# A four-layer graph network on one core: semaphores cleared beside gathers instead of behind a barrier at each stage's end, last tiles split between two engines and stored in pairs, and a reordered attention stage

## The chip, the cores and the metric

One core of one Trainium2 chip. The metric is the time of the device in microseconds (us), the median of several runs. Everything below that is read from a trace comes from one profiled execution of the kernel.

## The reference

Node features `x` are 50000 x 256 in float32, and 50000 edges run from `src` to `dst` (sorted by `dst`). Four residual layers follow each other, each closed by a layer norm over the 256 features:

```python
x = _layernorm(x + gin(x, src, dst))      # segment_sum(x[dst], src) + x, then two dense products
x = _layernorm(x + gcn(x, edges))         # two convolutions: (h @ W)[src] summed by dst, scaled by degrees
x = _layernorm(x + hops(x, src, dst, w))  # x, A x, A(A x) side by side, times a 768 x 256 matrix
x = _layernorm(x + gat(x, edges))         # softmax over 4 heads, heads of xt[dst] mixed
```

with, for the last one:

```python
xt = jnp.matmul(x, weight).reshape(-1, heads, out_ch)
alpha = jax.nn.softmax(jax.nn.leaky_relu(alpha_l + alpha_r, 0.01), axis=1)
tmp = jnp.einsum('nh,nhd->nd', alpha[:n], xt[col[:n]])
```

## The kernel before

The nodes, and the edges too, lie as 128 partitions x 392 columns. A column of 128 rows is a tile; 8 tiles make a group (`G`), so each stage has 49 groups (`NG`), and every tile has a ring of 4 group buffers (`R`). The program is a row of stages, each one a block: all engines leave it together, at a barrier. In order they are

- `constants`: index patterns, and three loads of edge arrays (source, target, weight), nine DMAs on the SP queue;
- the source sort: a sorting network on VectorE (DVE), beside which ScalarE (ACT) and TensorE (PE) already count source nodes (168 tiles). Then the sorted words go to memory and come back, and VectorE makes the table of row numbers (`src_other`), the "same key" flags and the fix-up row from them;
- `gin_e`, `gin_n`, `gcn_e`, `gcn_n`, `gcn_e`, `gcn_n`: for each convolution an edge stage (rows gathered by edge and summed in running fashion) and a node stage (one gathered row per node, added, transposed, multiplied, normed, stored);
- two hop stages (`hop_phase`), the node stage `hop_n`, and `gat`.

In every stage GpSimd (POOL) issues one indirect DMA per tile: `gather`, 128 rows of 1 KB. `gat` has two per tile, the features (`gat_A`) and four scores (`gat_L`). That makes 11 x 392 = 4312 gathers. Each engine has its own instruction queue and runs it in order; the engines wait for each other by semaphores. A gather for tile n waits only until the tile 32 before it has been used. A load of group g waits for group g-4.

**Ends of stages.** Each stage takes its semaphores from `semaphores(nc, ctx, name)`. When the stage's context closes, `give_back` clears them on GpSimd and puts a second all-engine barrier behind the clear, on top of the one at the block's end:

```python
    def give_back():
        nc.clear_and_free_semaphores(taken)
        nc.all_engine_barrier(sem_only=True)
```

There are 16 such places: constants, sort, `gin_e`, weight preparation, the two sets held by the sorts (all three behind `gin_e`), the nine further stages, and the weight sort.

**Last groups.** In node stages VectorE adds and measures (`residual`, `measure`), ScalarE takes the root (`roots`, L1622), VectorE makes scale and shift (`finish`), and ScalarE norms tile by tile (`norm`, L1615), 15 tiles behind. A group is stored in one DMA of 1 MB when all its 8 tiles are normed. `gcn_n` in its first form has no norm: ScalarE's `rectify` writes the tiles. In an edge or hop stage one more row, the sum of runs that cross partitions, is added at the end by an indirect DMA with accumulation (the fix, L1068 and L1261): it waits until all stores have landed (`wrote`), and the block ends when it has landed itself.

**Per-group factors.** In `node_phase` VectorE copies 128x8 factors at the head of each group (`copy_factors`, L1672 and L1673): one copy in `gin` and in the first `gcn_n`, two in the second.

**`gat_phase`.** TensorE: wait for the rows of a pair of tiles, turn tile t (L2032), multiply tile t-1 (L2021). ScalarE: copy the turned tile (L2072), keep the product of tile t-2 (L2049), at t = 2 the root of the group two before (L2053), at t = 3 the exponential of the group before (L2057), each with a table load, and one norm (L2063). VectorE runs group by group: `finish` of the group two before, then `attend` of the group before (scores, exponentials, products, a reduction of 3.6 us, the addition, statistics). SP loads and stores; a store of `out` is three DMAs (112, 15 and 1 partitions).

Of the kernel before, what the change touches and what calls it, by code (L numbers as in the profile page):

```python
# [18 lines left out]
F32 = mybir.dt.float32  # L19
# [7 lines left out]
P = 128  # L27
D = 256
# [6 lines left out]
HALF = 4  # L35
EPS = 1e-5
# [65 lines left out]
def semaphores(nc, ctx, name):  # L102


    taken = []

    def sem(n):
        taken.append(nc.alloc_semaphore(f"{name}_{n}"))
        return taken[-1]

    def give_back():
        nc.clear_and_free_semaphores(taken)
        nc.all_engine_barrier(sem_only=True)  # L113

    ctx.callback(give_back)
    return sem

# [30 lines left out]
class Core:  # L148


    def __init__(self, nc, s, ctx):
        self.nc, self.s, self.ctx = nc, s, ctx
        T = s.T
# [18 lines left out]
def constants(nc, c, runs, tables, edges):  # L172
# [3 lines left out]
    with ExitStack() as ctx:  # L176
        sem = semaphores(nc, ctx, "consts")
# [9 lines left out]
        padded, link = sem("padded"), sem("const_link")  # L187
        loaded = sem("edges_loaded")
# [3 lines left out]
        def _(e):  # L192
            e.iota(edges["key"][:, 0:T], pattern=[[1, T]], base=0, channel_multiplier=T).then_inc(padded, 1)
# [17 lines left out]
        def _(e):  # L211
# [7 lines left out]
            e.memset(edges["other"][:, 0:T], 0).then_inc(padded, 1)  # L219
            e.memset(edges["weight"][:, :], 0.0).then_inc(padded, 1)  # L220
# [22 lines left out]
            e.tensor_copy(c.identh[:, :], c.ident[:, :])  # L243

        @block.sync
        def _(e):
            cut = (P - 1) * T
            e.wait_ge(padded, 3)
            for src, dst in ((edges["key_dram"], edges["key"]), (edges["other_dram"], edges["other"]),
                             (edges["weight_dram"], edges["weight"])):  # L250
                body = src[0:cut].rearrange("(p t) -> p t", t=T)
                e.dma_start(dst[0:112, 0:T], body[0:112, :]).then_inc(loaded, 16)
                e.dma_start(dst[112:127, 0:T], body[112:127, :]).then_inc(loaded, 16)
                e.dma_start(dst[127:128, 0:s.last], src[cut:s.N].rearrange("(a t) -> a t", a=1)
                            ).then_inc(loaded, 16)
                if dst is edges["key"]:
                    e.wait_ge(zeroed, 1)
                    e.dma_start(runs[s.NP:s.NP + P, :], c.zero_rows[:, :]).then_inc(zero_put, 16)
            e.wait_ge(loaded, 16 * 9)
            e.wait_ge(zero_put, 16)  # L260

# [138 lines left out]
class WeightSort:  # L400
# [4 lines left out]
    def __init__(self, nc, c, edges, weight, moved, ctx):  # L405

        self.c, self.edges, self.weight, self.moved = c, edges, weight, moved
        sem = semaphores(nc, ctx, "weights")
# [39 lines left out]
class SourceSort:  # L448
# [3 lines left out]
    def __init__(self, nc, c, tabs, edges, sorted_dram, ctx):  # L452
# [3 lines left out]
        self.sem = sem = semaphores(nc, ctx, "src")  # L456
# [15 lines left out]
        self.link = sem("ends_link")  # L472
        self.counted_beside = self.s.full // R * R + R
# [63 lines left out]

    def sort(self):
# [3 lines left out]
        with ExitStack() as ctx:  # L542
            sem = semaphores(nc, ctx, "network")

            def sb(n, shape, dt):
# [3 lines left out]
            word = sb("word", [P, W], F32)  # L549
            network = Network(nc, c, "sort", sem, ctx, word)  # L550
            code, eq = sb("code", [P, T], F32), sb("eq", [P, T], F32)
            first_key, last_key, length = sb("first_key", [P, 1], F32), sb("last_key", [P, 1], F32), sb("length", [P, 1], F32)
            row_ps = ctx.enter_context(nc.psum_tensor("network_row", [P, 512], F32))
            link, in_order, stored, loaded, keys, row = (
                sem("links"), sem("in_order"), sem("stored"), sem("loaded"), sem("keys"), sem("row"))
            ordered = sb("ordered", [P, T], F32)
            with nc.Block(no_gpsimd_drain=True) as block:
                @block.vector
                def _(e):
# [25 lines left out]
                    e.wait_ge(loaded, 16)  # L585
                    parts = ordered[:, :].bitcast(U16).rearrange("p (t two) -> p t two", two=2)
# [439 lines left out]
def edge_phase(nc, c, name, table, tabs, runs, beside=None, prepare=None, beside_of=None, counts=None, sorter=None,  # L1026
# [6 lines left out]
    with ExitStack() as ctx:  # L1033
# [22 lines left out]
        with nc.Block(no_gpsimd_drain=True) as block:  # L1056
# [91 lines left out]
            def _(e):  # L1148
                if beside:
                    beside.split_sync(e, split_sems, *beside_of)  # L1150
# [1105 lines left out]
```

## Time and profile before

| | us |
|---|---|
| median of 3 runs (5846.28 to 5864.44) | 5850.39 |
| profiled execution, its own time | 5854.49 |
| its span, first to last instruction | 5852.8 |
| gathers of `gin_e` (first to last start) | 156.1 to 658.0 |
| `gin_n` | 681.1 to 1183.8 |
| both `gcn_e` | from 1211.0, last 2737.0 |
| `hop_e`, first and second | 3307.2 to 3796.3, 3818.1 to 4307.1 |
| `hop_n` | 4327.7 to 4816.7 |
| `gat` | 4835.2 to 5813.3 |

How to read it: 1.7 us of the execution's time lie outside the span. The table gives when GpSimd started the first and the last gather of a stage; what lies between the last of one and the first of the next is the stage's end and the next one's beginning. POOL is GpSimd, DVE VectorE, ACT ScalarE, PE TensorE matmul, SP the sync engine; "q" behind a name is its queue.

### The profile page before, as it was taken

Reading aid. Unit: us, or ns where it says so; the run is one execution under the profiler, and the core shown is the slowest. Engines: PE = TensorE matmul, PEld = TensorE weight load, DVE = VectorE, ACT = ScalarE, POOL = GpSimd, SP = SyncE. Lnnn points to the kernel's source line nnn. Section 1 sums busy time; section 2 is a strip of 40 time slices with the busy share of each in tenths; the row PEclk is TensorE's granted clock in tenths of the full one; section 3 lists DMA queues with packets and bytes.
Section 4 is the critical chain, followed back from the end, with each engine's and each line's share of the span. In section 5 each row is a group of like instructions: output and inputs, shape, how many; then the busy total and the mean of one; then the engine's idle time right before and its main releaser. Section 6 shows DMA issues by size and latency. Waiting matters only on the chain. (4 is left out here: it accounts for less than half of the span.)

```text
span 5852.8 us, 89655 instructions
## 1 busy us (share of the span) xinstructions
PE 3756.8 (64%) x17737; PEld 2746.5 (47%) x17737; DVE 4081.3 (70%) x11994; ACT 3263.4 (56%) x8400; POOL 4180.9 (71%) x4331
## 2 busy tenths in 40 slices
PE   5664499910018882001888799979989985666664
PEld 1110287710017772000666577767767774444443
DVE  9777699967753335776999766656666665766766
ACT  9783276633235553322666665556657674556555
POOL 0777677767777776777777677767767777777775
PEclk9755699965559996555999999999999997888887
DMA  0666699956668885666999799888879984545544
GB/s 5 199 210 203 204 307 306 306 190 205 209 217 305 312 307 202 203 203 238 328 347 345 279 318 317 314 298 318 316 267 319 317 310 142 164 154 156 166 154 133
DMA packets 387704, 1432.78 MB, mean 245 GB/s; under 512 B 100152, under 2 KB 157028, under 8 KB 281300
## 3 DMA queue, kind: packets, MB, share of 16 engines
q1 hardware_dynamic: 179060, 883.50, 41.8%
q0 software_dynamic: 201424, 496.26, 28.0%
q10 hardware_dynamic: 7056, 51.38, 2.2%
q14 instruction: 129, 1.06, 0.1%
q8 instruction: 35, 0.57, 0.0%
HBM read 881.97 MB, written 569.72 MB: 248 GB/s over the span
## 5 line engine op out<-in xcount | busy, mean ns | idle before, releaser
L137 POOL DMA_INDIRECT gcn_e_rows<-z,dst_other x784 | 761.3, 971 | 278.3 <-issue 223.6
L1310 PE MATMUL hop_e_out_ps<-w_hop,hop_e_hT 128*128 128x260 f32 x3136 | 832.1, 388 | 0.0
L1594 PE MATMUL gcn_n_out_ps<-w_gcn,gcn_n_hT 128*128 128x256 f32 x3136 | 812.8, 382 | 0.0
L1127 ACT ACTIVATE gcn_e_run<-gcn_e_run_ps 128x256 f32<-128x256 f32 x784 | 300.9, 384 | 719.3 <-DVE gcn_e_run_ps L1100 688.8
L1194 PE MATMUL gcn_e_carry<-gcn_e_run,dst_fix 128*128 128x256 f32 x4 | 2.4, 715 | 1028.7 <-ACT gcn_e_run L1127 1028.7
L137 POOL DMA_INDIRECT gin_e_rows<-in_x,src_other x392 | 383.8, 979 | 271.4 <-POOLq L113 152.3
L1310 PEld LDWEIGHTS hop_e_out_ps<-w_hop,hop_e_hT 128*128 128x128 f32 x3136 | 538.4, 192 | 64.9 <-ACT hop_e_hT L1342 8.7
L1100 DVE SCALAR_TENSOR_TENSOR gcn_e_run_ps<-gcn_e_run_ps,gcn_e_flag,gcn_e_rows 128x256 f32<-128x256 f32 x784 | 386.4, 493 | 253.1 <-DMA gcn_e_rows<-z,dst_other 216.6
L1594 PEld LDWEIGHTS gcn_n_out_ps<-w_gcn,gcn_n_hT 128*128 128x128 f32 x3136 | 538.8, 192 | 41.7
L2021 PE MATMUL gat_out_ps<-w_gat,gat_hT 128*128 128x260 f32 x1568 | 532.1, 473 | 3.8 <-ACT gat_XT L2049 3.6
L1642 ACT ACTIVATE gcn_n_hT<-gcn_n_hT_ps 128x256 f32<-128x256 f32 x784 | 301.1, 384 | 406.9 <-PE gcn_n_hT_ps L1581 398.7
L137 POOL DMA_INDIRECT gcn_n_A<-runs,dst_end x424 | 412.2, 972 | 136.5 <-issue 117.9
L1194 PEld LDWEIGHTS gcn_e_carry<-gcn_e_run,dst_fix 128*128 128x128 f32 x4 | 1.0, 312 | 1029.5 <-ACT gcn_e_run L1127 1029.5
L137 POOL DMA_INDIRECT gin_n_A<-runs,src_end x392 | 384.5, 981 | 131.8 <-issue 108.5
L137 POOL DMA_INDIRECT hop_e_rows<-x,src_other x392 | 370.8, 946 | 149.6 <-issue 105.1
L137 POOL DMA_INDIRECT gat_A<-x,edge_dst x392 | 370.7, 946 | 136.6 <-issue 118.5
L137 POOL DMA_INDIRECT hop_n_A<-hops,src_end x392 | 370.8, 946 | 123.3 <-issue 109.1
L137 POOL DMA_INDIRECT hop_e_rows<-runs,hop_index x392 | 370.8, 946 | 123.2 <-issue 111.2
L137 POOL DMA_INDIRECT gat_L<-scores,edge_src x392 | 369.9, 944 | 119.4 <-issue 119.4
L143 POOL DMA_INDIRECT gcn_n_A<-runs,dst_end x360 | 374.9, 1041 | 109.7 <-issue 105.2
L2032 PE MATMUL gat_hT_ps<-ident,gat_A 128*128 128x128 f32 x784 | 195.9, 340 | 382.6 <-DMA gat_L<-scores,edge_src 382.5
L1594 PE MATMUL hop_n_out_ps<-w_hop_x,hop_n_hT 128*128 128x260 f32 x1568 | 418.0, 389 | 21.0 <-DVE hop_n_O L1706 16.6
(371 smaller groups left out, 11027.9 us busy)
## 6 DMA issues: line engine op xcount, KB each, us to landing
gcn_n_X<-z SPq DMA_DIRECT2D x98, 1024.0 KB
runs<-gcn_e_run SPq DMA_DIRECT2D x96, 1024.0 KB
x<-gcn_n_O SPq DMA_DIRECT2D x49, 1040.0 KB
hop<-hop_e_made SPq DMA_DIRECT2D x49, 1040.0 KB
hop_e_first_made<-hop SPq DMA_DIRECT2D x49, 1040.0 KB
hops<-hop_e_made SPq DMA_DIRECT2D x49, 1040.0 KB
hop_n_X<-x SPq DMA_DIRECT2D x49, 1040.0 KB
z<-gin_n_O ACTq DMA_DIRECT2D x49, 1024.0 KB
```

The source lines that it names most:

```text
L137: return e.indirect_dma_start(out=out, out_offset=None, in_=table, in_offset=bass.IndirectOffsetOnAxis(ap=index, axis=0))
L143: return e.indirect_dma_start(out=out, out_offset=None, in_=table, in_offset=bass.IndirectOffsetOnAxis(ap=index, axis=0), bounds_check=row ...
L1100: e.scalar_tensor_tensor(out=out, in0=before, scalar=flag[b][:, t:t + 1], in1=rows[b][:, t, :], op0=ALU.mult, op1=ALU.add).then_inc(summed, 1)
L1127: e.activation(run[b][:, t, :], run_ps[t % RUNS][:, 0:D], ACT.Copy).then_inc(copied, 1)
L1194: e.matmul(carry_ps[:, 0:D], tabs["fix"][:, :], run[(NG - 1) % R][:, G - 1, :], start=True, stop=True).then_inc(carried, 1)
L1310: last = e.matmul(out_ps[o][:, 0:WIDE], hT[t % RINGS][:, k, :], weight[:, k, :], start=(k == 0), stop=(k == KC - 1))
L1594: last = e.matmul(dst, hT[o][:, k, :], weight[:, k, :], start=(k == 0 and bias is None), stop=(k == KC - 1))
L1642: e.activation(hT[o][:, :, :], hT_ps[o][:, 0:KC, :], ACT.Copy).then_inc(copied, 1)
L2021: last = e.matmul(out_ps[t % 2][:, 0:WIDE], hT[t % 2][:, k, :], weight[:, k, :], start=(k == 0), stop=(k == KC - 1))
L2032: last = e.transpose(hT_ps[t % 2][:, k, :], A[b][:, t, k * P:(k + 1) * P], c.ident[:, :])
```

## The change

1. **Clears.** `semaphores` no longer clears. It puts the used semaphores into a list `past`, and `clear_past` clears the list on GpSimd without a barrier, in a later stage behind its last gather. Only behind `gat` does one barrier remain.
2. **Edges.** The source array is loaded by SP, the target array by ScalarE's queue; the weights are loaded in `gin_e`, by SP.
3. **Ordered tables.** Of the sort's end, the store of the sorted words stays; the load and the tables made from it (`tables_sync`, `tables_vector`, `tables_tensor`) move to the head of `gin_e`. The gathers wait until `src_other` is written.
4. **Last groups.** The last group of `gin`, `gcn_n`, `hop_n` and both outputs of the hop stages is stored in four pairs of tiles (`last_store`, `pairs`); in `gat` in two halves. The last group's norms are split: ScalarE tiles 0 to 3, VectorE tiles 4 to 7 (`SHARED = 4`, `normed_too`). In the first hop stage the fix waits only for the runs, not for `made`.
5. **Factors.** `copy_factors` moves from VectorE to ScalarE, to tile 6 of the group before.
6. **`gat`.** TensorE multiplies tile t-1 before it waits for the rows of tile t; ScalarE keeps tile t-1 before it copies tile t, and takes root and exponential both at t = 0; norms are 18 tiles behind, not 20.

The core of the diff:

```diff
-    def give_back():
-        nc.clear_and_free_semaphores(taken)
-        nc.all_engine_barrier(sem_only=True)
-    ctx.callback(give_back)
+    ctx.callback(past.extend, taken)
+def clear_past(nc, past):
+    nc.clear_and_free_semaphores(past)
+    past.clear()
...
             @block.gpsimd
             def _(e):
+                if counts:
+                    e.wait_ge(counts.others, 1)
                 for n in range(T):
...
+                clear_past(nc, c.past)
                 e.wait_ge(fix_sum, 1)
                 e.wait_ge(wrote, 1)
...
+                if first_hop:
+                    pairs(rows_of(runs), run[lb], summed, put_run[lb])
+                    all_landed(put_run)
+                    e.sem_inc(wrote, 1)
+                pairs(rows_of(out), made[lb], kept, put[lb])
+                all_landed(put)
+                if not first_hop:
+                    e.sem_inc(wrote, 1)
...
+        def last_store(e):
+            g, b = NG - 1, (NG - 1) % R
...
+            order = [(t, t < SHARED) for t in range(0, G, Q)]
+            if normed_out:
+                order = [(t, mine) for k in range(0, SHARED, Q) for t, mine in ((k, True), (SHARED + k, False))]
...
+                    for t in range(SHARED, G):
+                        e.tensor_scalar(O[b][:, t, 0:D], O[b][:, t, 0:D], scale[b][:, t:t + 1], shift[b][:, t:t + 1],
+                                        ALU.mult, ALU.add).then_inc(normed_too, 1)
...
                 def body(g, b):
-                    if summed_in:
-                        copy_factors(g, b)
...
+                        if summed_in and t == G - 2 and not (isinstance(g, int) and g == NG - 1):
+                            copy_factors(g + 1, (b + 1) % R)
...
                     for t in range(G):
                         n = g * G + t
+                        late = back(g, b, t, 1)
+                        if late is not None:
+                            product(*late)
                         wait_rows(e, got, g, b, t, 2)
...
                         last.then_inc(turned, 1)
-                        late = back(g, b, t, 1)
-                        if late is not None:
-                            product(*late)
```

Three places show what this does to the instruction queues. The first is GpSimd's queue from `gin_n` over the edge stage behind it; ISA rows are clears of semaphores and the releases of barriers. Before:

```order
L137 DMA gin_n_A<-runs,src_end 128x256 x392
L1521 UNCONDITIONAL_BRANCH
L112 ISA x2
L1057 UNCONDITIONAL_BRANCH
L137 DMA gcn_e_rows<-z,dst_other 128x256 x392
L1068 DMA runs<-gcn_e_fixed,dst_fix_row 50304x256
L1056 UNCONDITIONAL_BRANCH
L112 ISA x2
```

Changed:

```order
L142 DMA gin_n_A<-runs,src_end 128x256 x392
L120 ISA
L1604 UNCONDITIONAL_BRANCH
L1093 UNCONDITIONAL_BRANCH
L142 DMA gcn_e_rows<-z,dst_other 128x256 x392
L120 ISA
L1107 DMA runs<-gcn_e_fixed,dst_fix_row 50304x256
L1092 UNCONDITIONAL_BRANCH
```

The clear now stands in front of the branch that ends the block, and in front of the fix, and the barrier that stood with it is gone.

The second is VectorE's queue at the end of the sort; `network_` are the sort's own tiles. Before:

```order
L583 TENSOR_SCALAR src_differ<-src_differ 128x128
L587 CAST src_other<-network_ordered 128x392
L588 CAST network_code<-network_ordered 128x392
L589 COPY network_first_key<-network_code 128x1
L589 COPY network_last_key<-network_code 128x1
L591 MEMSET src_same 128x1
L592 TENSOR_TENSOR src_same<-network_code 128x391
L593 TENSOR_SCALAR network_eq<-network_code,network_first_key 128x392
L594 TENSOR_REDUCE network_length<-network_eq 128x1
```

Changed (the first row is still the sort's; the branches end its block and begin those behind it):

```order
L637 TENSOR_SCALAR src_differ<-src_differ 128x128
L611 UNCONDITIONAL_BRANCH
L1112 UNCONDITIONAL_BRANCH
L583 CAST src_other<-src_ordered 128x392
L584 CAST src_code<-src_ordered 128x392
L585 COPY src_first_key<-src_code 128x1
L585 COPY src_last_key<-src_code 128x1
L587 MEMSET src_same 128x1
L588 TENSOR_TENSOR src_same<-src_code 128x391
L589 TENSOR_SCALAR src_eq<-src_code,src_first_key 128x392
L590 TENSOR_REDUCE src_length<-src_eq 128x1
```

The same operations now stand behind the block's end, in `gin_e`, ahead of its first group.

The third is ScalarE's queue in `gat`. Before, tiles 2 and 3 of the last group:

```order
L2072 ACTIVATE gat_hT<-gat_hT_ps 128x256
L2049 ACTIVATE gat_XT<-gat_out_ps 128x260
L2053 ACT_TABLE_LOAD
L2053 ACTIVATE gat_small<-gat_small 128x8
L2063 ACTIVATE gat_O<-gat_O,gat_shift,gat_scale 128x256
L2072 ACTIVATE gat_hT<-gat_hT_ps 128x256
L2049 ACTIVATE gat_XT<-gat_out_ps 128x260
L2057 ACT_TABLE_LOAD
L2057 ACTIVATE gat_score<-gat_score 128x32
```

Changed, tile 0 of the last group:

```order
L2164 ACTIVATE gat_XT<-gat_out_ps 128x260
L2168 ACT_TABLE_LOAD
L2168 ACTIVATE gat_small<-gat_small 128x8
L2190 ACTIVATE gat_hT<-gat_hT_ps 128x256
L2172 ACT_TABLE_LOAD
L2172 ACTIVATE gat_score<-gat_score 128x32
L2178 ACTIVATE gat_O<-gat_O,gat_shift,gat_scale 128x256
```

The product of the tile before is kept first, and the root stands ahead of the copy of the turned tile.

## Rows read from the trace of the kernel before

**Rows 1.** The page: busy time of each engine, its share, instructions.

```profile
PE 3756.8 (64%) x17737; PEld 2746.5 (47%) x17737; DVE 4081.3 (70%) x11994; ACT 3263.4 (56%) x8400; POOL 4180.9 (71%) x4331
```

**Rows 2.** Groups by line, GpSimd: busy us, mean ns | idle before, releasers.

```profile
L137 POOL DMA_INDIRECT gin_n_A<-runs,src_end x392 | 384.5, 981 | 131.8 <-issue 108.5 <-POOLq L113 12.7 <-DVE gin_n_h L1685 10.7
...
L143 POOL DMA_INDIRECT gcn_n_A<-runs,dst_end x360 | 374.9, 1041 | 109.7 <-issue 105.2 <-DVE gcn_n_h L1688 4.6
L137 POOL DMA_INDIRECT hop_e_rows<-x,src_other x392 | 370.8, 946 | 149.6 <-issue 105.1 <-POOLq L113 30.4 <-DVE hop_e_run L1392 13.4
```

**Rows 3.** Timeline, `constants`: start, duration, instruction, [idle before, releaser].

```profile
5.12 0.22 DVE L243 CAST identh<-ident 128x128 f16<-128x128 f32 x1
...
5.68 0.25 SPq L254 DMA_DIRECT2D edge_weight<-in_edge_weight  x1
...
8.45 0.16 DVE L568 MEMSET network_word<- 128x120 f32 x1 [3.11 <-PEq L113]
```

**Rows 4.** Timeline, end of the sort.

```profile
148.85 0.36 SPq L607 DMA_DIRECT2D network_ordered<-sorted_src  x1
...
151.36 0.36 DVE L587 CAST src_other<-network_ordered 128x392 int32<-128x392 uint16 x1 [4.10 <-DMA network_ordered<-sorted_src]
...
153.42 0.51 PE L495 MATMUL src_hist<-src_step_lo,src_step_hi 128*128 128x392 f16 x1 [0.30 <-ACT src_step_lo L489]
...
156.09 1.42 POOL L137 DMA_INDIRECT gin_e_rows<-in_x,src_other  x1 [152.28 <-POOLq L113]
```

**Rows 5.** Timeline, first `gcn_e` to first `gcn_n`.

```profile
1717.86 1.62 POOL L1068 DMA_INDIRECT runs<-gcn_e_fixed,dst_fix_row  x1 [7.52 <-SPq L1174]
1722.74 2.04 SPq L1504 DMA_DIRECT2D gcn_n_X<-z  x4
```

**Rows 6.** Timeline, first VectorE instruction of `gin_n`.

```profile
680.40 2.60 DVE L1768 RECIPROCAL dinv<-degree 128x392 f32<-128x392 f32 x1 [6.82 <-PEq L113]
```

**Rows 7.** Timeline, end of `gin_n`.

```profile
1201.11 4.04 ACT L1615 ACTIVATE gin_n_O<-gin_n_O,gin_n_shift,gin_n_scale 128x256 f32<-128x256 f32 x8 [0.43 <-ACT gin_n_O L1615]
...
1210.43 0.27 DVE L1078 MEMSET gcn_e_run_ps<- 128x256 f32 x1 [10.09 <-PEq L113]
```

**Rows 8.** End of first `gcn_n`: timeline, DMA rate in 40 slices of 2229:2240.

```profile
2232.09 0.33 SPq L1519 DMA_DIRECT2D z<-gcn_n_O  x1
...
GB/s 0 0 0 0 0 0 0 0 0 0 0 0 0 0 477 477 447 417 387 238 417 477 477 0 0 0 0 0 0 0 0 0 0 0 0 0 0 45 164 253
...
2237.26 0.27 DVE L1078 MEMSET gcn_e_run_ps<- 128x256 f32 x1 [10.77 <-PEq L113]
```

**Rows 9.** End of first hop stage: timeline; a DMA's median us to landing.

```profile
3807.61 0.42 DVE L1406 COPY hop_e_fixed<-hop_e_carry 128x256 f32<-128x256 f32 x1
...
3812.36 1.62 POOL L1261 DMA_INDIRECT runs<-hop_e_fixed,src_fix_row  x1 [15.16 <-SPq L1300]
3817.41 0.33 SPq L1286 DMA_DIRECT2D hops<-bias_row  x1
...
runs<-hop_e_fixed,src_fix_row POOLq DMA_INDIRECT x1, 3.9
```

**Rows 10.** Instructions of tile `gat_out_ps`: ns min/median/max, first and last start.

```profile
L2021 PE MATMUL gat_out_ps<-w_gat,gat_hT x1568: 382/385/800, 4845.5 to 5823.7; 128*128 128x260 f32 x196
```

**Rows 11.** Timeline, end of `gat`.

```profile
5818.36 0.69 PE L2032 MATMUL gat_hT_ps<-ident,gat_A 128*128 128x128 f32 x2 [3.81 <-DMA gat_L<-scores,edge_src]
5818.84 1.94 PE L2021 MATMUL gat_out_ps<-w_gat,gat_hT 128*128 128x260 f32 x4
...
5824.12 0.39 ACT L2049 ACTIVATE gat_XT<-gat_out_ps 128x260 f32<-128x260 f32 x1 [0.76 <-PE gat_out_ps L2021]
...
5825.51 1.28 ACT L2053 ACT_TABLE_LOAD   x1
...
5842.51 4.04 ACT L2063 ACTIVATE gat_O<-gat_O,gat_shift,gat_scale 128x256 f32<-128x256 f32 x8 [0.47 <-DVE gat_shift L1443]
...
5847.41 1.06 SPq L1996 DMA_DIRECT2D spill<-gat_O  x1
```

## What the change should do

> **What bounds the kernel now.** I read the page's busy shares first. No engine is near full: VectorE 70%, GpSimd 71%, ScalarE less [rows 1]. So shares alone decide nothing, and the next view is what ended GpSimd's idle time, in the groups by line. Nearly all of it is "issue", that is, nothing the profile shows, and about 0.3 us for each gather [rows 2]. The table of stages gives the same pace from outside: 391 steps in the 489.1 us of the first hop stage are 1.251 us for each gather, of which 0.946 us are the gather itself [rows 2]. Hence 4312 gathers take 5390 us of 5852.8, and a bit more where the mean is higher: 981 ns in `gin_n` makes (981 - 946) x 392 = 13.7 us [rows 2]. The rest is what stands before the first gather, at 156.09 [rows 4], and between stages, where GpSimd has nothing to issue: 13 to 30 us from a stage's last gather to the next one's first. The change adds no gather and removes none. It works on the rests, so I sum them end by end. Work beside the gathers costs nothing as long as 20.0 us per group of 16 gathers (10.0 of 8) aren't exceeded, and returns nothing if it becomes shorter.
>
> **A barrier and a clear.** No row shows one alone. The fix of the first `gcn_e` is issued at 1717.86 [rows 5] and such a fix lands after 3.9 us [rows 9], at 1721.76. The next stage starts at 1722.74 [rows 5]. So the block's own barrier, the clear and the second barrier take 0.98 us together, and the last two, which go, I take as 0.4. Bounds: 0.3 (a clear and a barrier can't be much under a third) and 0.6. Behind `gin_e` four such places lie in 6.82 us of idle VectorE [rows 6], which would allow 1.7 each, but the test of `unsorted` and its jump lie there too, so this is a ceiling and not a price. 15 places go. Two are in the start, the other 13 save 13 x 0.4 = **5.2** (3.9 to 7.8). The clears themselves now stand behind a stage's last gather on GpSimd. Behind them is only the fix, which waits for `wrote` some 10 us longer, so they cost nothing.
>
> **Start.** `constants`: VectorE's last operation ends at 5.34, SP issues its last load until 5.93, and the next stage starts at 8.45 [rows 3]; the last load's landing is what ends it. With five loads fewer on SP the end moves to VectorE's (one memset later) and one barrier, some 5.95: **-2.5**. At the sort's end something speaks against the change. Now the table load is issued at 148.85, 2.5 us later the cast to `src_other` starts, and this and all behind it lie beside ScalarE's and TensorE's counting, whose last matmul ends at 153.93 [rows 4]. After the change the load stands behind the block's end: 153.93 + 0.4 (barrier) + 2.51 (load) + 0.36 (cast) + 0.15 (release) = 157.35, against 156.09: **+1.3**. VectorE's casts and comparisons then run beside the first gathers. The first gather takes 1.42 us even now, against the mean of 0.946 [rows 2, 4], and I give 0.3 for further stretched ones, at most one per operation. Start together: -2.5 + 1.3 + 0.3 = **-0.9** (-2.5 to +1.5).
>
> The Trainium skill ("SBUF — State Buffer", section "Who interferes with whom") says that a copy, a cast or a tensor_scalar in a two-port mode holds the port pair shared with GpSimd for the whole instruction, and that ScalarE never does. By that rule the moved casts hit the first gathers, and the factor copies that go to ScalarE free them; the second is rival D below.
>
> **Ends of node stages.** In `gin_n` ScalarE norms eight tiles in 4.04 us from 1201.11, the store of 1 MB goes out then, and the next stage begins at 1210.43 [rows 7], 5.28 us later. Two engines with four tiles each end after 2.02 us. The last pair is then 0.25 MB, where 1 MB flows from 2233.0 to 2235.6, the slices with over 200 GB/s [rows 8]: 2.6 us of data, so up to 2.0 less. Four issues of some 0.33 us [rows 8] go out in step with the norms and may end 1 us late. 2.0 + 2.0 - 1.0 = 3.0 (2.0 to 4.0). The same form ends `gcn_n`'s second and `hop_n`: 3 x 3.0 = **9.0**. The first `gcn_n` has no norm; only pairs help: three quarters of 2.6, **2.0** (1.0 to 2.3).
>
> **Hop stages.** The first: the fix's row is ready at 3808.03, but it is issued at 3812.36, since it waits for SP's last store, and the next stage begins 5.05 us later [rows 9]. Now it waits for the runs alone, stored in pairs. The runs' last pair should land about 0.4 us behind the row's being ready: **3.9** (1.9 to 4.3); then `made`'s stores are late next, which end inside the fix's 3.9 us. The second hop stage still waits for every store; only the pairs help, by the same data time: **1.7** (1.0 to 2.0).
>
> **`gat`'s end.** The last rows land at 5818.36; two turns, the products and the copies lie between this and the keep at 5824.12, then two norms and the root's table load at 5825.51 [rows 11]. In the new order it is turn, copy, product twice over: 2 x (0.69 + 0.38 + 1.94) = 6.0 us instead of 5.8, but the two norms stand behind the loads: +0.2 - 1.0 = -0.8 (the copy's 0.38 by the keep's 0.39, [rows 11]). Scale and shift are ready at 5842.5, the norms take 4.04, and SP issues three DMAs until 5848.47 [rows 11]. VectorE's half is ready after some 1 us, ScalarE's after 2; six issues in 3.8 us end at 5847.3, and the last large piece is half as large: 1.2 + 1.3 = 2.5. Together **3.3** (1.5 to 5.5).
>
> **Factor copies.** 49 + 49 + 98 = 196 copies of 128x8 leave VectorE. A gather held for a whole copy would lose at most 0.22 us, the cast of 128x128 [rows 3]: 43 us in all, or the whole excess of 13.7 in `gin_n` [rows 2]. But the two hop stages keep one flag copy of the same size per group, 98 in all, and their gathers have the lowest mean, 946 ns [rows 2]. This is the nearest row; I take **2.5** (0 to 20).
>
> **Inside `gat`.** Product before turn takes nothing from GpSimd, whose 2.5 us per tile set the pace: 0.
>
> **Sum**: 0.9 + 5.2 + 9.0 + 2.0 + 3.9 + 1.7 + 3.3 + 2.5 = 28.5. The profiled execution took 5854.49, 4.1 us above the median of the runs; 5854.5 - 28.5 = 5826.0, and less 4.1 gives 5821.9, said as **5822**. Within 0.3% (17.5 us, to 5832.9) is about what a measurement of this kernel can't tell from no change.
>
> **Rivals.**
> A. *Ends halve at best.* A store's end is mostly a fixed time from issue to receipt (5.28 us for 2.6 us of data, [rows 7, 8]), and the small pieces queue behind each other. Then node ends give 1.5 each and `gcn_n` 1.0, hops 2.5, `gat` 1.5, copies 0, the start +0.5: 4.5 + 1.0 + 2.5 + 1.5 + 5.2 - 0.5 = 14 us: 5836. For it: a landing isn't a rate. Against it: the norms' halving doesn't hang on stores. 0.12.
> B. *`gat`'s chain becomes the pace* (slower). TensorE and ScalarE now go strictly in turn: product, turn, copy, product. At the faster clock a product is 1.94 x 382/800 = 0.93 us, the turn 0.69 x 382/800 = 0.33 [rows 10, 11], and with the copy 0.38 and 0.1 of hand-over 1.74 per tile, 14 per group against 20.0. At the lower, 0.69 + 0.38 + 1.94 = 3.0, 24 per group: over. It decides where more than half of the tiles run slow ((20 - 14)/(24 - 14) = 0.6). Against it: the median matmul has 385 ns, near the minimum [rows 10], so most are fast. All slow would be 49 x 4 = 200 us; a group at 20.9 gives 49 x 0.9 = 44, less 28.5: +15.5, about 5866. 0.05.
> C. *Factor copies late on ScalarE.* In the second `gcn_n` (mean 1041 ns, [rows 2]) the engines follow GpSimd closely. If ScalarE reaches tile 6's copies late, VectorE's add of the next group waits: two copies of some 0.25 each, 0.5 x 49 = 24 us: 5822 + 24 = 5846, same. Against it: they stand two tiles ahead of their use, and ScalarE is the engine with most room [rows 1]. 0.04.
> D. *The copies held the gathers.* Then the excess over 946 ns shrinks by half or more: 13.7 in `gin_n` and (1041 - 946) x 360 = 34 in the second `gcn_n` [rows 2]; half is 24 us, 21 more than in the sum: 5801. For it: the means. Against: the hop stages, and that both node stages also have wide operations. 0.07.
>
> The forecast itself (5810 to 5832): 0.72. **Range**: A and part of C at the top, D's edge below: 5804 to 5838. Faster by over 0.3%: the forecast and D, less a tail, 0.78. Same: A and C, 0.16. Slower: B and a tail, 0.06.
>
> **What would show it.** The first gather at about 155, and `constants` left near 6. Gaps from the last gather's end to the next stage's first, of 3 to 5 us less behind node stages; in each end two norms' groups, one on VectorE. The first hop stage's fix issued within 1 us of its row. Mean gathers of 975 or so in `gin_n`; under 960 would be D, a pace in `gat` over 1.25 us per gather B. I am wrong if the stages' own lengths move, by an engine that I called covered, or if the ends keep their length because receipts and not data or norms set them.

## The result and the profile after

| | before | changed |
|---|---|---|
| median of 20 runs | 5851.42 | 5874.95 |
| lowest and highest | 5846.28 to 5864.44 | 5844.77 to 5933.22 |
| ratio to before, 95% interval | | 1.0054 (1.0034 to 1.0074) |
| profiled execution, its span | 5854.49, 5852.8 | 5851.47, 5849.7 |

The change made the kernel slower, by 0.4% in the medians and 0.5% by the ratio, where 5822 and a range of 5804 to 5838 were forecast, and it made the time uncertain: twelve of the 20 runs lie between 5844 and 5883, eight between 5915 and 5934. The ratio is taken over the single runs without the two slowest (5932.65 and 5933.22), so it isn't the quotient of the medians, 1.0040. The profile comes from one of the best runs, so it shows the loss at its smallest.

Read the page first: the engines' totals, the chain that ended last, and the group of the attention stage's product, against [rows 1] and [rows 10]. The last line is the same group of the kernel before:

```profile
PE 3862.2 (66%) x17737; PEld 2780.8 (48%) x17737; DVE 4072.4 (70%) x11815; ACT 3301.2 (56%) x8580; POOL 4177.4 (71%) x4331
...
PE 11%; ACT 4%; issue 2%; POOL 1%; DVE 0%; DMA 0%; ACTq 0%; DVEq 0%; POOLq 0%
PE gat_out_ps L2136 10%; ACT gat_hT L2190 2%; PE gat_hT_ps L2150 1%; ACT L2168 1%; POOL gat_A L142 0%; ACT gat_XT L2164 0%; POOL gat_L L142 0%; ACT gat_small L2168 0%; DMA gat_L<-scores,edge_src 0%; DVE gat_mix_ps L2247 0%; DVE gat_prod L2243 0%; DVE gat_stats L2258 0%; DVE gat_O L2252 0%; ACT gat_O L2178 0%; ACTq L2085 0%
...
L2136 PE MATMUL gat_out_ps<-w_gat,gat_hT 128*128 128x260 f32 x1568 | 610.3, 525 | 271.0 <-ACT gat_hT L2190 271.0
...
L2021 PE MATMUL gat_out_ps<-w_gat,gat_hT 128*128 128x260 f32 x1568 | 532.1, 473 | 3.8 <-ACT gat_XT L2049 3.6
```

TensorE is busy for 105 us more with the same 17737 instructions. The chain that ended last runs back through the attention stage's product, copy and turn for 11% and 4% of the span, some 880 us: that stage is no longer paced by the gathers. The product waits 271 us for ScalarE's copy; before, TensorE was idle for 3.8 us in all in front of it. How far it falls behind stands in the first and last starts of the two tiles (ns min/median/max, first and last start):

```profile
L142 POOL DMA_INDIRECT gat_L<-scores,edge_src x392: 940/944/961, 4814.7 to 5791.6; - x196
...
L2136 PE MATMUL gat_out_ps<-w_gat,gat_hT x1568: 382/487/802, 4823.8 to 5823.8; 128*128 128x260 f32 x196
```

The last product starts 5823.8 - 5791.6 = 32.2 us behind the last gather; before it was 5823.7 - 5813.3 = 10.4. GpSimd came to the stage 21.8 us earlier and left it 21.7 earlier, and TensorE ended where it had ended before. The gathers themselves keep their pace of 1.25 us: a gather waits only for the tile 32 before it, and a lag of 32.2 us (13 tiles) doesn't reach so far. One tile after the other, TensorE and then ScalarE, around the beginning of a new group (tile 0):

```profile
5299.93 2.10 PE L2136 MATMUL gat_out_ps<-w_gat,gat_hT 128*128 128x260 f32 x4 [0.47 <-ACT gat_hT L2190]
5301.82 0.64 PE L2150 MATMUL gat_hT_ps<-ident,gat_A 128*128 128x128 f32 x2
5302.93 1.62 PE L2136 MATMUL gat_out_ps<-w_gat,gat_hT 128*128 128x260 f32 x4 [0.47 <-ACT gat_hT L2190]
...
5307.20 1.14 PE L2136 MATMUL gat_out_ps<-w_gat,gat_hT 128*128 128x260 f32 x4 [0.53 <-ACT gat_hT L2190]
5308.18 0.38 PE L2150 MATMUL gat_hT_ps<-ident,gat_A 128*128 128x128 f32 x2
5309.10 1.14 PE L2136 MATMUL gat_out_ps<-w_gat,gat_hT 128*128 128x260 f32 x4 [0.53 <-ACT gat_hT L2190]
...
5311.07 1.14 PE L2136 MATMUL gat_out_ps<-w_gat,gat_hT 128*128 128x260 f32 x4 [0.61 <-ACT gat_hT L2190]
5312.05 0.38 PE L2150 MATMUL gat_hT_ps<-ident,gat_A 128*128 128x128 f32 x2
5314.48 2.10 PE L2136 MATMUL gat_out_ps<-w_gat,gat_hT 128*128 128x260 f32 x4 [2.05 <-ACT gat_hT L2190]
```

```profile
5312.25 0.39 ACT L2164 ACTIVATE gat_XT<-gat_out_ps 128x260 f32<-128x260 f32 x1 [0.82 <-PE gat_out_ps L2136]
5312.65 1.28 ACT L2168 ACT_TABLE_LOAD   x1
5313.95 0.21 ACT L2168 ACTIVATE gat_small<-gat_small 128x8 f32<-128x8 f32 x1
5314.06 0.36 ACT L2190 ACTIVATE gat_hT<-gat_hT_ps 128x256 f32<-128x256 f32 x1
```

A product starts 3.00 us after the last one at the lower clock (the granted clock from 5299.9 to 5302.9 is 0.50), 1.90 at the faster (5309.10 - 5307.20, at 1.00), and 3.41 at tile 0 (5314.48 - 5311.07), because ScalarE loads the root's table between keeping one tile and copying the next. In this run the row of steps comes back group for group: 3.41, 3.00, 3.00, 3.00, 2.37, 1.90, 1.89, 1.90 = 20.47 us, where eight tiles of gathers take 20.0. The excess of 0.47 in nearly all of 49 groups is the lost 22 us.

The ends did become shorter. In `gin_n` (VectorE), against [rows 7]:

```profile
1195.83 0.17 DVE L1507 SCALAR_TENSOR_TENSOR gin_n_shift<-gin_n_small,gin_n_scale 128x8 f32<-128x8 f32 x1
1196.03 1.38 DVE L1886 TENSOR_SCALAR gin_n_O<-gin_n_O,gin_n_scale,gin_n_shift 128x256 f32<-128x256 f32 x4
1203.81 0.27 DVE L1119 MEMSET gcn_e_run_ps<- 128x256 f32 x1 [6.40 <-PEq L1604]
```

Here 1203.81 is 7.8 us behind the factors (1196.00), where it was some 10.0 (1210.43 [rows 7]). But this doesn't arrive in the stage's whole length: from `gin_n`'s first gather to the next stage's first it took 530.5 us, and 529.9 before. The last factors came 20.9 us behind the last gather's end instead of 15.6, and in further traces of the same code this lag lies anywhere from 14.4 to 26.0, which is more than the end's gain.

And in the first hop stage, against [rows 9] (the fix waits for its row, no longer for a store):

```profile
3793.86 0.42 DVE L1470 COPY hop_e_fixed<-hop_e_carry 128x256 f32<-128x256 f32 x1
3794.01 1.80 SPq L1351 DMA_DIRECT2D hop<-hop_e_made  x4
3794.78 1.62 POOL L1309 DMA_INDIRECT runs<-hop_e_fixed,src_fix_row  x1 [9.86 <-DVE hop_e_fixed L1470]
3799.91 0.33 SPq L1334 DMA_DIRECT2D hops<-bias_row  x1
```

### The profile page after: what moved, and what is told of

Its sections match the earlier page's. It is cut to its first block and busy times, and to the rows that moved or that the text cites. A ratio compares the mean times of both kernels' runs of the same rounds, so it can differ in the third digit from the quotient of the medians.

```text
span 5849.7 us, 89188 instructions
## 1 busy us (share of the span) xinstructions
PE 3862.2 (66%) x17737; PEld 2780.8 (48%) x17737; DVE 4072.4 (70%) x11815; ACT 3301.2 (56%) x8580; POOL 4177.4 (71%) x4331
## 5 line engine op out<-in xcount | busy, mean ns | idle before, releaser
L2136 PE MATMUL gat_out_ps<-w_gat,gat_hT 128*128 128x260 f32 x1568 | 610.3, 525 | 271.0 <-ACT gat_hT L2190 271.0
L2136 PEld LDWEIGHTS gat_out_ps<-w_gat,gat_hT 128*128 128x128 f32 x1568 | 354.8, 251 | 436.3 <-ACT gat_hT L2190 378.9
```

The costliest lines, as they stand in the source:

```text
L2136: last = e.matmul(out_ps[t % 2][:, 0:WIDE], hT[t % 2][:, k, :], weight[:, k, :], start=(k == 0), stop=(k == KC - 1))
```

## The experiments

Eleven kernels, each compared with runs of the kernel before on its own chip (medians of 5852 to 5856 there). "Lag" is the start of the attention stage's last product behind that of its last gather.

**1. The old attention order in the changed kernel.**

```diff
 # TensorE, tile t
-product(t - 1)
 wait for the rows of t; turn(t)
+product(t - 1)
 # ScalarE, tile t
-keep(t - 1); root at t == 0
 copy(t)
-exponential at t == 0
+keep(t - 2); root at t == 2; exponential at t == 3
-NORM = 2 * G + 2
+NORM = 2 * G + 4
```

> The changed kernel with the attention stage's order of before (turn, then product; copy, then keep two tiles back; root at t = 2, exponential at t = 3; norms 20 tiles behind); clears, tables, split ends stay. Theory chain: in the changed stage TensorE and ScalarE go strictly in turn, 1.90 us per tile at the faster clock, 3.00 at the lower, and 1.5 more at tile 0 for the root's table load, 20.47 us per group against the 20.0 of the gathers; TensorE starts 9 us behind the gathers and ends 34 behind. With the old order the lag stays under 10 us all through and all that the ends saved (21.8 us up to the stage's first gather, 2 to 3 behind) is left: 5851.4 - 24 = 5827, with runs within 15 us of each other. Rival, the rest does it (late clears, tables beside gathers or the split end disturb the last stage, the order doesn't): 5850 to 5930 again, spread over 80 us as the changed kernel.

Measured: 5830.48 (5826.48 to 5835.01), ratio 0.9957 (0.9944 to 0.9970), lag 9.6. The rest of the change gains 0.4%, and the spread is gone. The two medians are 44 us apart; each taken against its own kernel before, 23.5 slower and 24.0 faster, they are 47.5 apart. So the reordered attention stage costs the whole loss, and the rival falls.

**2. The new attention order in the kernel before** (the same edit the other way round, on the kernel before).

> The kernel before with the attention stage's new order alone. Theory chain: nothing is saved at the ends, the lag grows as in the changed kernel: 5851.4 + 25 to +105, a median near 5897 (the changed kernel's 5875 + 22), spread over some 80 us. Rival, the rest does it: 5851 within 0.3%, narrow.

Measured: 5923.63 (5916.14 to 5926.67), ratio 1.0114 (1.0101 to 1.0127), lag 64. The direction is as expected; the median (5897) and the spread (80 us, measured 10.5) are not. The order alone is enough for the loss. The window 4900:5750 of this kernel (us; busy us of each engine; granted clock, DMA share, GB/s):

```profile
4900.00:5750.00 850.00, 612.61 (x1884) 410.74 (x1884) 551.79 (x1305) 491.36 (x1101) 629.80 (x668) 0.71 0.48 149
```

Its steps from product to product are the same 1.90, 3.00 and 3.41 us, but the lower clock falls on other tiles. In the changed kernel's profile three tiles of every group take 3.00 us; here it is five, four and one in turn, and more tiles that are partly slow, so the groups take 23.2, 22.3 and 19.3 us, 21.6 on average. The third experiment's trace shows such a row of three as well.

**3. Root behind the copy.**

```diff
 keep(t - 1)
-if t == 0: roots(g - 2)
 copy(t)
+if t == 0: roots(g - 2)
 if t == 0: exponents(g - 1)
```

> The changed kernel; at t = 0 ScalarE copies the turned tile first and takes root and exponential behind it. Theory chain with the table load as the last straw: the 1.5 us at tile 0 leave the chain as far as TensorE's next product and turn cover them. TensorE's group falls from 20.47 to some 19.0 to 19.5, under 20.0, the lag stays at 9 to 12 us, and the time is 5825 to 5832, narrow. Theory chain without the load mattering (the two loads together, 2.8 us, only hit tile 1 instead): 20.5 per group again, 5850 to 5930. Rival, the rest does it: no change, 5875.

Measured: 5903.52 (5894.51 to 5906.28), ratio 1.0080 (1.0068 to 1.0092), lag 62: the number that I expected was wrong, and the trace says why (ScalarE, then TensorE):

```profile
5292.30 0.38 ACT L2188 ACTIVATE gat_hT<-gat_hT_ps 128x256 f32<-128x256 f32 x1
5292.70 1.28 ACT L2168 ACT_TABLE_LOAD   x1
5293.99 0.21 ACT L2168 ACTIVATE gat_small<-gat_small 128x8 f32<-128x8 f32 x1
5294.22 1.28 ACT L2172 ACT_TABLE_LOAD   x1
5295.67 0.23 ACT L2172 ACTIVATE gat_score<-gat_score 128x32 f32<-128x32 f32 x1 [0.17 <-DVE gat_score L2235]
5295.81 0.58 ACT L2178 ACTIVATE gat_O<-gat_O,gat_shift,gat_scale 128x256 f32<-128x256 f32 x1
5296.30 0.36 ACT L2164 ACTIVATE gat_XT<-gat_out_ps 128x260 f32<-128x260 f32 x1
```

```profile
5292.73 1.14 PE L2136 MATMUL gat_out_ps<-w_gat,gat_hT 128*128 128x260 f32 x4 [0.53 <-ACT gat_hT L2188]
5293.71 0.38 PE L2150 MATMUL gat_hT_ps<-ident,gat_A 128*128 128x128 f32 x2
5296.99 0.49 PE L2136 MATMUL gat_out_ps<-w_gat,gat_hT 128*128 128x260 f32 x1 [2.89 <-ACT gat_hT L2188]
```

With both loads and a norm in one gap ScalarE is away for 3.6 us (5292.70 to 5296.30), a product at the faster clock covers 1.1 of it, and this tile takes 4.26 us where the changed kernel's takes 3.41. The loads are in the chain on either side of the copy.

**4. TensorE's old order, ScalarE's new one.**

```diff
-product(t - 1)
 wait for the rows of t; turn(t)
+product(t - 1)
```

> The changed kernel; TensorE turns tile t before it multiplies tile t-1, as before, ScalarE's new order stays (keep t-1, then copy t). Theory chain: the turn is hidden, the chain is product, keep, copy: 1.94 + 0.39 + 0.38 = 2.7 at the lower clock, 1.8 at the faster, and the root's 1.5; with four tiles of each 4 x 2.7 + 4 x 1.8 + 1.5 = 19.5 per group, just under 20.0: 5826 to 5840, and some runs with more slow tiles up to 5870. If only TensorE's order matters: 5827, as narrow as before. Rival, the rest does it: 5875.

Measured: 5837.30 (5831.36 to 5846.08), ratio 0.9965 (0.9953 to 0.9978), lag 15.0. Taking the turn alone out of the chain brings back nearly everything; ScalarE's new order may cost some 7 us more than the old one (5837.3 against 5830.5 on the same chip, lag 15.0 against 9.6), but the intervals of the ratios overlap.

**5. No table loads in the attention stage.**

```diff
-e.activation(small[b][:, 3, :], small[b][:, 2, :], ACT.Sqrt)
+e.activation(small[b][:, 3, :], small[b][:, 2, :], ACT.Copy)
-e.activation(score[b % 2][:, 2, :, :], score[b % 2][:, 1, :, :], ACT.Exp)
+e.activation(score[b % 2][:, 2, :, :], score[b % 2][:, 1, :, :], ACT.Copy)
```

> The changed kernel; in the attention stage alone the root and the exponential are replaced by plain copies of the same tiles, so no function table is loaded there (root and softmax's exponential are left out of the computation). Theory, the load in the chain is the last straw: a group loses the 1.5 us at tile 0 and falls to 8 tiles of 1.9 or 3.0, 19.6 us with four of each: no growing lag, 5826 to 5840 and narrow; where five or more of eight tiles run at the lower clock (20.7) it would still grow, to 5870 at most. Rival, product, turn and copy in turn are too slow by themselves: 5870 to 5900 again.

Measured: 5828.65 (5828.43 to 5833.56), ratio 0.9961 (0.9948 to 0.9975), lag 7.4. With the turn, the copy and the product still strictly in turn, the stage keeps up. So two things must come together: the strict turns and a load inside them. Taking out either one (this run, the fourth) gives back nearly all of the loss.

**6. TensorE's new order, ScalarE's old one** (the first experiment's kernel with `product(t - 1)` ahead of the wait for rows).

> The changed kernel with TensorE's new order (product of t-1, then the wait for rows and the turn of t) and ScalarE's old one (copy t, keep t-2, root at t = 2, exponential at t = 3, norms 20 behind). With the fourth run (TensorE old, ScalarE new: 5837) and the first (both old: 5830) it completes the square. Theory chain: TensorE alone makes the turn, the copy and the product serial; a tile is 1.9 or 3.0 us, a load of 1.5 us is partly under the product: 19.6 to 22 per group, so most of the loss is here: 5860 to 5910. Rival, both orders are needed for the loss: 5830 to 5840.

Measured: 6159.85 (6144.15 to 6163.93), ratio 1.0524 (1.0510 to 1.0538), far beyond both numbers. TensorE:

```profile
5396.63 0.63 PE L2150 MATMUL gat_hT_ps<-ident,gat_A 128*128 128x128 f32 x2
5398.11 2.07 PE L2136 MATMUL gat_out_ps<-w_gat,gat_hT 128*128 128x260 f32 x4 [0.84 <-ACT gat_XT L2164]
5399.97 0.63 PE L2150 MATMUL gat_hT_ps<-ident,gat_A 128*128 128x128 f32 x2
5401.45 0.77 PE L2136 MATMUL gat_out_ps<-w_gat,gat_hT 128*128 128x260 f32 x1 [0.84 <-ACT gat_XT L2164]
```

The product now also waits for the keep behind the copy, 3.34 us from product to product, and TensorE no longer leaves the lower clock from 4865 us to the stage's end. Here the gathers are held too: from first to last they take 1229 us instead of 978, and the lag is 75.8. The windows 4900:5750 of this kernel, the kernel before, the changed one, the fourth, the fifth and the eleventh, in that order, each with a fence of its own (window, us; busy us of each engine; granted clock, DMA share, GB/s):

```profile
4900.00:5750.00 850.00, 634.08 (x1524) 413.68 (x1524) 445.52 (x1042) 384.63 (x886) 507.11 (x537) 0.50 0.39 121
```

```profile
4900.00:5750.00 850.00, 532.53 (x2040) 394.87 (x2040) 593.49 (x1407) 504.14 (x1190) 642.73 (x681) 0.81 0.50 157
```

```profile
4900.00:5750.00 850.00, 616.32 (x1991) 416.73 (x1990) 579.93 (x1371) 518.94 (x1162) 642.82 (x681) 0.75 0.50 155
```

```profile
4900.00:5750.00 850.00, 605.04 (x2026) 408.51 (x2025) 593.71 (x1388) 510.37 (x1179) 642.82 (x681) 0.78 0.51 158
```

```profile
4900.00:5750.00 850.00, 570.66 (x2050) 379.09 (x2050) 593.57 (x1404) 414.51 (x1112) 642.54 (x682) 0.85 0.51 157
```

```profile
4900.00:5750.00 850.00, 570.92 (x2722) 454.59 (x2721) 594.93 (x1402) 503.91 (x1189) 642.87 (x681) 0.85 0.51 157
```

The granted clock is 0.50 where a tile takes 3.34 us, 0.75 in the changed kernel (0.81 before), 0.85 without loads. Among the kernels with a new order in this stage a longer group goes with a lower clock over it (26.8 us and 0.50; 21.6 and 0.71 in the second; 20.5 and 0.75; 20.1 and 0.78 in the fourth), and a lower clock makes the group longer. The runs show the two together; they weren't tried apart.

**7. Clears and second barriers back at every end** (on the first experiment's kernel).

```diff
-    ctx.callback(past.extend, taken)
+    def give_back():
+        nc.clear_and_free_semaphores(taken)
+        nc.all_engine_barrier(sem_only=True)
+    ctx.callback(give_back)
```

> The first experiment's kernel (old attention order) with every stage's clear and second barrier back at its end. In the profiles an edge stage's fix to the next stage's first gather fell from 5.6 to 5.0 us, and the same stretch behind gin_e, with four clears, from 14.4 to 9.1. If these are the clears' price: 9 x 0.65 + 5.3 + 1.5 for the start's two = 12 to 13 us, so 5830.5 + 12.5 = 5843. By the prediction's 0.4 each: 5836.

Measured: 5842.02 (5836.46 to 5850.35), ratio 0.9984 (0.9975 to 0.9993). That is 11.5 us over the first experiment, 16 by the ratios: the clears' share of the first experiment's gain of 24 us is a half to two thirds.

**8. Factor copies back on VectorE** (on the first experiment's kernel; `copy_factors` as before).

> The first experiment's kernel with the factor copies back on VectorE. The prediction's term: +2.5, 5833. Rival, a copy on VectorE holds gathers for its length: up to +25, 5855. Third way: the copies sit badly on ScalarE in the second gcn_n, whose stretch to the next stage didn't shrink (555.3 before, 554.5 and 556.7 after, though the end was cut by 3): then -3, 5827.

Measured: 5828.14 (5823.56 to 5832.87), ratio 0.9958 (0.9945 to 0.9972). The medians don't part it from the first (5830.48). The traces do: from the second `gcn_n`'s first gather to the hop stage's it takes 550.5, 549.3 and 552.1 us in the three kernels with the copies on VectorE and the new ends (this one and the next two), and 553.7 to 556.7 in the changed kernel and the first, third, fourth and fifth, with the copies on ScalarE and the same ends. That is some 4 us. But three traces with the copies on VectorE and the old ends (the kernel before, the second and the eleventh) have 555.3 to 556.8, and their ends are 2.3 us longer, which leaves 553.0 to 554.5. So the move costs 0 to 4 us there; a gain isn't to be seen. Nor did the copies hold the gathers to any large extent: those of `gin_n` take 499.3 to 502.3 us in seven traces with the copies on ScalarE and 499.9 to 503.9 in six with them on VectorE.

**9. One last store of 1 MB in each node stage, and 10. all last norms on ScalarE** (both on the eighth's kernel):

The edits in words:

```diff
-for t, mine in order: wait for that pair; store tiles t, t + 1
+wait for all eight; store the group
```

```diff
-VectorE norms tiles 4 to 7 of the last group
+ScalarE norms all eight; pairs stored in order
```

> The eighth run's kernel (old attention order, factor copies on VectorE) with one store of 1 MB for the last group of every node stage; the hop stages and the attention stage keep their pieces, the norms stay split. The prediction gave the pairs some 1 us per normed stage and 2.0 in the first gcn_n: +5, so 5833. Rival, the ends hang on receipts and not on data: +0 to 2, 5829. In the profile: first gcn_n's last gather to the next stage's first, 11.0 in the changed kernel, is 13 by the first, 11 to 12 by the second.

> The eighth run's kernel with all norms of the last groups on ScalarE, node stages and attention stage; pairs and halves stay. ScalarE's eight take 4.04 us where four take about 2.07, so the last pair goes out 2.0 later in four stages: +8, 5836. Rival, the four issues of SP in a row (2.86 us from 1197.81 in gin_n) set the end, not the norms: the last pair would then go out 4.1 us behind the factors instead of 4.6, the same or less: +0 to 2, 5829.

Measured: 5827.46 (5825.24 to 5831.68), ratio 0.9947 (0.9933 to 0.9961), and 5831.93 (5828.13 to 5834.53), ratio 0.9957 (0.9943 to 0.9970). The medians again are too near each other, but from a stage's last factors (the end of `shift`) to the next stage's first gather the traces agree to 0.1 us:

| us | `gin_n` | second `gcn_n` | `hop_n` |
|---|---|---|---|
| before | 10.6 | 10.7 | 10.8 |
| seventh (split, pairs; clears at ends) | 8.8 | 9.5 | 10.3 |
| changed, eighth (split, pairs) | 8.3 | 8.4 | 9.2 |
| ninth (split, no pairs) | 7.8 | 8.2 | 9.3 |
| tenth (pairs, no split) | 8.3 | 8.4 | 9.2 |

Splitting the norms and storing in pairs do not add: with pairs the split is worth nothing, and with the split the pairs cost up to 0.5. (`gat`'s end, with its two halves, is 9.0 us without the split and 8.1 to 8.7 in the traces with it.) `gin_n`'s end in the tenth:

```profile
1194.58 4.04 ACT L1700 ACTIVATE gin_n_O<-gin_n_O,gin_n_shift,gin_n_scale 128x256 f32<-128x256 f32 x8 [0.43 <-ACT gin_n_O L1700]
1195.70 3.28 SPq L1593 DMA_DIRECT2D z<-gin_n_O  x4
1201.68 0.27 DVE L1119 MEMSET gcn_e_run_ps<- 128x256 f32 x1 [7.80 <-PEq L1604]
```

and in the ninth:

```profile
1200.05 1.38 DVE L1880 TENSOR_SCALAR gin_n_O<-gin_n_O,gin_n_scale,gin_n_shift 128x256 f32<-128x256 f32 x4
1200.72 2.07 ACT L1702 ACTIVATE gin_n_O<-gin_n_O,gin_n_shift,gin_n_scale 128x256 f32<-128x256 f32 x4 [0.43 <-ACT gin_n_O L1702]
1202.82 0.38 SPq L1593 DMA_DIRECT2D z<-gin_n_O  x1
1207.34 0.27 DVE L1119 MEMSET gcn_e_run_ps<- 128x256 f32 x1 [5.91 <-PEq L1603]
```

The stretch is the time from the factors to the end of SP's last issue and from there to the next stage's first operation. With split and pairs it is 4.7 and 3.1 us (1196.00, 1200.67, 1203.81), since SP's four issues in a row take 2.86; with ScalarE alone 5.1 and 2.7 (1193.89, 1198.98, 1201.68); with one store 3.2 and 4.1 (1200.02, 1203.20, 1207.34). Smaller pieces land sooner and go out later by as much or by a little more. Only the first `gcn_n`, which has no norms, shows the pairs: 10.9 us from its last gather to the next stage in the eighth, 13.1 in the ninth; other traces with pairs have 10.8 to 12.6.

**11. Each tile turned twice in the kernel before.**

```diff
-for k in range(KC):
+for k in list(range(KC)) * 2:
     last = e.transpose(hT_ps[t % 2][:, k, :], A[b][:, t, k * P:(k + 1) * P], c.ident[:, :])
```

> The kernel before; in the attention stage TensorE turns each tile twice into the same place, nothing else. A tile is then 4 products and 4 turns without any wait between them: about 1.4 us at the faster clock and 2.9 at the lower, against 2.5 of the gathers; copies, keeps and table loads stay out of the chain. Theory, any TensorE tile over 2.5 us at the lower clock lets the stage fall behind: the clock in the stage falls below the 0.81 of before and the time rises, 5870 to 6000. Rival, it needs the hand-overs and the loads in the chain, since a group of four fast and four slow tiles takes only 17.2 of 20.0: 5851 to 5860, lag under 15 us.

Measured: 5858.95 (5854.24 to 5869.41), ratio 1.0004 (0.9995 to 1.0013). A third more matmuls in the attention stage (2722 against 2040 in the window) change nothing, and the granted clock is 0.85. More TensorE work without hand-overs is harmless, even with 2.6 us per tile at the lower clock (5303.98 - 5301.34); what hurts is the work in turn with a load in it.

```profile
5301.34 1.12 PE L2032 MATMUL gat_hT_ps<-ident,gat_A 128*128 128x128 f32 x4 [4.92 <-DMA gat_L<-scores,edge_src]
5302.25 1.94 PE L2021 MATMUL gat_out_ps<-w_gat,gat_hT 128*128 128x260 f32 x4
5303.98 1.06 PE L2032 MATMUL gat_hT_ps<-ident,gat_A 128*128 128x128 f32 x4
```

TensorE came to these tiles with 4.92 us of idle time: it catches up and waits for rows, as [rows 11] show it before.

## Why the prediction was wrong

The sum for the ends was near enough; the term **"Inside `gat`": 0** was the step that failed. It cost 44 us in the median (5874.95 against the first experiment's 5830.48), 14 to 103 over the single runs. The reason given for the 0, that GpSimd sets the pace, held for the gathers (some 978 us before and after), and the time was lost behind them: TensorE's lag at the end was 32.2 us instead of 10.4. This is also why B's sign, "a pace in `gat` over 1.25 us per gather", didn't appear although B came true.

- *The mechanism was in the text, as rival B, with the price wrong.* B gave 1.74 and 3.0 us per tile and let it decide at 60% slow tiles. Measured: 1.90 and 3.00, and 1.5 more at tile 0, since the change puts the root's table load ahead of the copy. I had its 1.28 us [rows 11] and used it only for the stage's tail. Put in, the group is 8 x 1.90 + 1.51 + 1.10 for each slow tile, over 20.0 from three slow tiles on. B's chance of 0.05 rested on five of eight; the changed kernel has three and part of a fourth.
- *The median of [rows 10] couldn't clear B.* 385 ns says that over half of the matmuls are fast, which is so, and B needed less than half of them slow. The granted clock of the stage was 0.81 even before, a mean over the levels 0.5 and 1, so (1 - 0.81) / 0.5 = 38% of its time was spent at the lower one: about three tiles of eight.
- *It wasn't asked what a late stage does to the clock.* From 0.81 it fell to 0.75, in the second run to 0.71 and in the sixth to 0.50.
- *"A barrier and a clear", 0.4 each, was too low.* Behind edge stages the stretch from fix to gathers fell by 0.7 (5.6 to 5.0 and 4.9), behind `gin_e` with four places by 5.3 (14.4 to 9.1), behind the node stages by 0.5 to 1.1. The seventh run gives 11.5 to 16 in all against 5.2 with the start's two apart. The ceiling of 1.7 that [rows 6] allowed was nearer for `gin_e` than the value taken.
- *"Ends of node stages", 3 x 3.0, was too high.* Split and pairs gave 1.8, 1.2 and 0.5 (first row less second), 3.5 of 9.0. This is in part rival A's mechanism, that a store's end is mostly time from issue to receipt: 4.1 us for 1 MB, still 3.1 for the last pair, and SP's four issues in a row ate the rest. From first gather to the next stage's first, `gin_n`, the second `gcn_n` and `hop_n` moved by +0.6, -0.8 and -2.1 us where 3.4 less was forecast for each (3.0 and the barrier's 0.4), so the stages' own lengths moved as well, which the prediction named as a sign of being wrong. (The slices over 200 GB/s in [rows 8] are nine of 0.275 us, 2.5 us and not 2.6; nothing hangs on it.) The first `gcn_n`'s 2.0 was right: 13.9 became 11.0, 0.7 of it the barrier's.
- *The start* was right: the next stage began at 6.04 (forecast 5.95), the table load took its path behind the block, and the first gather came at 155.03, not 156.09: the forecast's sum of all but the 0.3 gives 154.9.
- *Hop stages*: the fix was issued 0.5 us after its row was ready, not 4.3; the first stage's stretch from last gather to fix fell from 15.2 to 9.9, by 5.3 against 3.9. In the second that stretch fell from 13.9 to 12.7, by 1.2 against 1.7.
- *`gat`'s end*: from the factors to the end 10.3 became 8.1 us, 2.2 against 2.5. The other 0.8, from the new order, can't be seen behind TensorE's lag.
- *Factor copies*: 2.5 saved by the forecast, 0 to 4 lost in the second `gcn_n`, the direction of rival C. Rival D, from the Trainium skill's "Who interferes with whom" ("SBUF — State Buffer"), wanted a mean gather under 960 ns in `gin_n`; it is 972 to 980 with the copies on ScalarE and 974 to 984 with them on VectorE. Whether a part of these few ns is the copies' can't be told.

Up to the attention stage's first gather the changed kernel had gained 21.8 us of the 25.2 forecast. That is luck: twice the forecast or more for the clears makes up for the node ends and the copies. It is also one pair of traces; six kernels that are alike up to there (the changed one, the first and the third to sixth) start this gather between 4808.6 and 4824.4, three like the one before between 4831.1 and 4837.6.

What stays open: why the same kernel's runs fall into two heaps, 5845 to 5883 and 5915 to 5934. The granted clock over the whole run parts them without overlap, 0.810 to 0.816 in the first and 0.801 to 0.806 in the second. No trace of the second heap was kept; the rows of three groups in the second and third experiments, 21.6 us on average against 20.47, show that the lower clock can fall on the tiles in more than one steady way. The second heap must be a slower one still, since it has the ends' gain in it: 5925 - 5830.5 = 94 us over 49 groups is 1.9 more than 20.0 in each, an estimate. What picks one wasn't found.

## What to carry to other kernels

Before an order is changed so that two engines take strict turns, write the whole round for one tile at the lower clock and at the faster, put in everything that stands between the two hand-overs, a table load once per group too, and compare the group with the budget at the share of slow tiles that the granted clock shows; leave room, since the share itself grew here with the round. To see such a stage fall behind, compare the consumer's last start with the producer's, not the producer's pace. Keep one tile of lookahead, above all where a table load lies in the round: its absence, not the amount of work, cost the time here. The lowest ratio was that of the changed kernel with the old attention order, the factor copies left on VectorE and one last store, 0.9947 (0.9933 to 0.9961), but the first, eighth and tenth experiments' intervals overlap it. Smaller last stores and split norms bought the same 2 us of `gin_n`'s end, not 4.

## What was not expected of the hardware

TensorE can stay at the lower clock for nearly a whole stage while it never rests for as much as 1 us between two tiles: in the sixth run the granted clock was 0.50 over 1251 us, where the eleventh, with a third more matmuls, had 0.85 in its window:

```profile
4865.00:6116.00 1251.00, 933.31 (x2241) 609.28 (x2242) 659.75 (x1551) 569.80 (x1309) 699.78 (x741) 0.50 0.37 115
```

And a clear with a second barrier behind it cost 0.5 us at `gin_n`'s end, and 1.3 each where four stood behind each other (5.3 behind `gin_e`).
